# A mixture-of-experts layer: the gate's bias on VectorE, the dispatch table read a step a DMA, the last step projected like the others

### What is the reference?

```python
x = x + conv_ref(layernorm_c(x), ...)        # channel gate from a covariance square root
t = tokens(x)                                # per core: 4 images x 256 tokens, 64 channels
u = layernorm(t)
logits = einsum('bsd,de->bse', u, gate_w) + gate_b            # 16 experts
top_probs, top_idx = top_k(softmax(logits), 2)                # normalised to sum 1
dispatch = sum(one_hot(top_idx, 16) * top_probs[..., None])
h1 = einsum('bsd,edh->bseh', u, w1)                           # hidden 128
h2 = einsum('bsd,edh->bseh', u, w2)
expert_out = einsum('bseh,eho->bseo', silu(h1) * h2, w3)
out = t + einsum('bseo,bse->bso', expert_out, dispatch)
```

### What does the change do?

The bias matmuls of `logits` go; `search` adds the bias while it takes the logits out of PSUM. For the first pair, `logits` waits for the left and the right half of the turned tokens separately. The table is written by a DMA on ScalarE's queue instead of SyncE's, laid out in HBM so that one read serves both halves of the partitions. The first pair's steps 3 to 7 have a read each; its plain part is read behind the second pair's first two steps. GpSimd's order of scalings and weighings is changed. The last step of all is projected like the others into the accumulator; this is copied in two halves, each turned back by TensorE, and VectorE adds the residual.

```diff
-DISPATCH_PARTS = ((slice(3, 4), slice(4, 5), slice(5, EP), slice(0, PLAIN)), (slice(0, 1), slice(1, 2), slice(2, 4), slice(4, EP)))
+DISPATCH_PARTS = (tuple(slice(k, k + 1) for k in range(PLAIN, EP)) + (slice(0, PLAIN),), (slice(0, 1), slice(1, 2), slice(2, 4), slice(4, EP)))
-    dispatch = nc.dram_tensor("dispatch", (PAIRS, E, J, P), F32, kind="Internal").ap()
-    dispatch_v = dispatch.rearrange("n (k two) j p -> two n k (j p)", two=2)
+    dispatch = nc.dram_tensor("dispatch", (PAIRS, 2, EP, J, P), F32, kind="Internal").ap()
+    dispatch_v = dispatch.rearrange("n two k j p -> n two (k j p)")
...
 sync:
-                    for two in range(2):
-                        sp.dma_start(disp[halves[two], q, own, :], dispatch_v[two, q, own, :].partition_broadcast(HALF)).then_inc(disp_in[q][i][two], 16)
-            write_table(0)
-            read_table(0, (0, 1, 2, 3))
-            write_table(1)
-            read_table(1, (0, 1, 2, 3))
+                    k = own.stop - own.start
+                    sp.dma_start(disp[:, q, own, :].rearrange("p k t -> p (k t)"), dispatch_v[q, :, own.start * TOK:own.stop * TOK].unsqueeze(1).broadcast_to([2, HALF, k * TOK])).then_inc(disp_in[q][i], 16)
+            read_table(0, range(EP - PLAIN))
+            read_table(1, (0, 1))
+            read_table(0, (EP - PLAIN,))
+            read_table(1, (2, 3))
...
 gpsimd:
             for n in range(4, EP):
                 scale(n)
+            scale(8)
+            scale(9)
             weigh(0)
             weigh(1)
+            scale(10)
             add(1)
-            scale(8)
-            scale(9)
             weigh(2)
+            scale(11)
             add(2)
-            scale(10)
-            scale(11)
             scale(12)
...
 scalar:
             def keep_dispatch(q):
                 act.wait_ge(dispatch_T, q + 1)
                 nc.scalar.activation(dT[:, q, :], dispatch_psum, ACT.Copy).then_inc(dT_kept, 1)
+                act.wait_ge(dT_kept, q + 1)
+                act.dma_start(dispatch[q].rearrange("two k j p -> (two k j) p"), dT[:, q, :]).then_inc(dispatch_out[q], 16)
...
-            act.wait_ge(projected, scaled(STEPS - 2))
-            nc.scalar.activation(acc[:, 1, :], acc_psum[1][:, :], ACT.Copy).then_inc(acc_kept, 1)
-            act.wait_ge(last_left, 1)
-            nc.scalar.activation(o_buf[:, 1, 0:J * C // 2], ps_last[0][:, 0:J * C // 2], ACT.Copy).then_inc(o_left, 1)
+            act.wait_ge(projected, scaled(STEPS - 1))
+            for own, kept in zip(columns, (acc_left, acc_right)):
+                nc.scalar.activation(acc[:, 1, own], acc_psum[1][:, own], ACT.Copy).then_inc(kept, 1)
...
 vector:
+                dve.wait_ge(gb_in, 16)
                 if c == 0:
                     for i in range(2):
-                        last = nc.vector.tensor_copy(lg[:, c, i::2, :], bank[6 + i][:, 0:J // 2 * E].rearrange("p (j e) -> p j e", e=E))
+                        last = nc.vector.tensor_tensor(lg[:, c, i::2, :], bank[6 + i][:, 0:J // 2 * E].rearrange("p (j e) -> p j e", e=E),
+                                                       gb[:].unsqueeze(1).broadcast_to([P, J // 2, E]), ALU.add)
...
-            dve.wait_ge(last_right, 1)
-            nc.vector.tensor_copy(o_buf[:, 1, J * C // 2:], ps_last[1][:, 0:J * C // 2]).then_inc(o_right, 1)
+            for i, (turned, done) in enumerate(((last_left, o_left), (last_right, o_right))):
+                own = slice(i * J // 2 * C, (i + 1) * J // 2 * C)
+                dve.wait_ge(turned, 1)
+                nc.vector.tensor_tensor(o_buf[:, 1, own], ps_last[i][:, 0:J // 2 * C], xs[:, 1, own], ALU.add).then_inc(done, 1)
...
 tensor:
-                pe.wait_ge(gb_in, 16)
                 if c == 0:
                     pe.wait_ge(conv1_kept, PAIRS)
                     pe.wait_ge(pooled_kept, PAIRS)
-                    pe.wait_ge(xst_left, 1)
-                    pe.wait_ge(xst_right, 1)
...
-                if c == 0:
-                    for h, part in enumerate(halves):
-                        first_row = slice(part.start, part.start + 1)
-                        nc.tensor.matmul(bank[6 + h][:, 0:J // 2 * E], ones[first_row, :], gb[first_row, :].unsqueeze(1).broadcast_to([1, J // 2, E]),
-                                         start=True, stop=False)
-                    for j in range(J):
-                        part = halves[j % 2]
-                        last = nc.tensor.matmul(logits_psum(c, j), xst[part, c, j * P:(j + 1) * P], gw[part, :], start=False, stop=(j >= J // 2))
...
+                for j in range(J):
+                    if c == 0 and j % 2 == 0:
+                        pe.wait_ge((xst_left, xst_right)[j // 2], 1)
+                    part = halves[j % 2] if c == 0 else halves[0]
+                    last = nc.tensor.matmul(logits_psum(c, j), xst[part, c, j * P:(j + 1) * P], gw[part, :], start=True, stop=True)
...
-            for i in range(2):
-                residual_last(i)
-            project_last(0)
-            untranspose_last()
-            project_last(1)
+            project(STEPS - 1)
+            untranspose_last(0)
+            untranspose_last(1)
```

More of the change, by code:

```diff
@@ L145, in build @@
         first = sb("first", [P, PAIRS, 2, J, E])
-        dtok = sb("dtok", [P, PAIRS, E, J])
+        dtok = sb("dtok", [P, PAIRS, 2, EP, J])
         dT = sb("dT", [E * J, PAIRS, P])
@@ L190, in build @@
         dispatch_out = sems("dispatch_out", PAIRS)
-        disp_in = [[sems(f"disp_in{q}_{i}_", 2) for i in range(len(DISPATCH_PARTS[q]))] for q in range(PAIRS)]
+        disp_in = [sems(f"disp_in{q}_", len(DISPATCH_PARTS[q])) for q in range(PAIRS)]
         h1_made, h2_made, silu_done, hidden_made, xd_made = sem("h1_made"), sem("h2_made"), sem("silu_done"), sem("hidden_made"), sem("xd_made")
         y_made, y_kept, weighed, summed = sem("y_made"), sem("y_kept"), sem("weighed"), sem("summed")
-        projected, acc_kept, acc_T, last_left, last_right = sem("projected"), sem("acc_kept"), sem("acc_T"), sem("last_left"), sem("last_right")
+        projected, acc_kept, acc_left, acc_right, acc_T, last_left, last_right = sem("projected"), sem("acc_kept"), sem("acc_left"), sem("acc_right"), sem("acc_T"), sem("last_left"), sem("last_right")
         o_half, o_made, o_left, o_right = sem("o_half"), sem("o_made"), sem("o_left"), sem("o_right")
@@ L265, in _ @@
             sp.dma_start(w3[:, :, :], ffn_w3.rearrange("e h o -> h e o")).then_inc(w3_in, 16)
-            def write_table(q):
-                sp.wait_ge(dT_kept, q + 1)
-                sp.dma_start(dispatch[q].rearrange("e j p -> (e j) p"), dT[:, q, :]).then_inc(dispatch_out[q], 16)
             def read_table(q, parts):
@@ L327, in weights @@
                 pool.wait_ge(first_weighed, 2 * (c + 1))
-                nc.gpsimd.tensor_tensor(dtok[:, c].rearrange("p e j -> p j e"), first[:, c, 0], first[:, c, 1], ALU.add).then_inc(dispatch_made, 1)
+                nc.gpsimd.tensor_tensor(dtok[:, c].rearrange("p two k j -> p j k two"), first[:, c, 0].rearrange("p j (k two) -> p j k two", two=2),
+                                        first[:, c, 1].rearrange("p j (k two) -> p j k two", two=2), ALU.add).then_inc(dispatch_made, 1)
             def arrive(q, k):
@@ L332, in arrive @@
                     if k == own.start:
-                        for two in range(2):
-                            pool.wait_ge(arrived[two], 16)
+                        pool.wait_ge(arrived, 16)
             def scale(n):
@@ L614, in search @@
                 dve.wait_ge(logits_made, c + 1)
+                dve.wait_ge(gb_in, 16)
                 if c == 0:
                     for i in range(2):
-                        last = nc.vector.tensor_copy(lg[:, c, i::2, :], bank[6 + i][:, 0:J // 2 * E].rearrange("p (j e) -> p j e", e=E))
-                else:
-                    last = nc.vector.tensor_copy(lg[:, c], bank[7][:, 0:J * E].rearrange("p (j e) -> p j e", e=E))
+                        last = nc.vector.tensor_tensor(lg[:, c, i::2, :], bank[6 + i][:, 0:J // 2 * E].rearrange("p (j e) -> p j e", e=E),
+                                                       gb[:].unsqueeze(1).broadcast_to([P, J // 2, E]), ALU.add)
+                else:
+                    last = nc.vector.tensor_tensor(lg[:, c], bank[7][:, 0:J * E].rearrange("p (j e) -> p j e", e=E),
+                                                   gb[:].unsqueeze(1).broadcast_to([P, J, E]), ALU.add)
                 last.then_inc(logits_kept, 1)
@@ L809, in transpose_dispatch @@
                 pe.wait_ge(logits_kept, q + 1)
-                nc.tensor.transpose(dispatch_psum, dtok[:, q, :, :].rearrange("p e j -> p (e j)"), ident[:]).then_inc(dispatch_T, 1)
+                nc.tensor.transpose(dispatch_psum, dtok[:, q].rearrange("p two k j -> p (two k j)"), ident[:]).then_inc(dispatch_T, 1)
             def expand(n):
@@ L852, in project @@
                 for e in range(2):
```

(8 more changed lines are left out.)

### What does the profiler show before the change?

How to read it: one execution, slowest core, us unless ns; L and a number is a source line. 1 busy time by engine, 2 the same in 40 slices (tenths; PEclk the granted TensorE clock), 3 DMA queues, 4 the chain that set the end, 5 groups by cost and what they waited for, 6 DMA issues and landing times.

```text
span 84.1 us, 1330 instructions; the slowest of 8 cores (81.5 to 84.1 us)
## 1 busy us (share of the span) xinstructions
PE 71.8 (85%) x400; PEld 36.2 (43%) x400; DVE 44.9 (53%) x175; ACT 31.9 (38%) x80; POOL 32.9 (39%) x58
## 2 busy tenths in 40 slices
PE   0039999976679999999697899999999999999980
PEld 0015766965448333363251334435244243452770
DVE  5598635426882978359516332735708438458010
ACT  6005523432120335653637024706636255055210
POOL 6156000220600260023635999999659930000000
PEclk9999999999999999999999999999999999999997
DMA  0312994810000000295997049699800000010002
GB/s 9 124 23 67 205 195 85 191 33 8 0 0 0 0 0 16 56 179 118 254 228 173 16 131 151 100 246 211 166 0 0 8 0 0 0 62 0 0 0 62
DMA packets 8295, 6.56 MB, mean 78 GB/s; under 512 B 3424, under 2 KB 6240, under 8 KB 8288
## 3 DMA queue, kind: packets, MB, share of 16 engines
q1 hardware_dynamic: 8288, 6.47, 36.5%
HBM read 6.14 MB, written 0.33 MB: 77 GB/s over the span
## 4 chain that ended last, share of the span: by engine, by line
PE 63%; DMA 15%; DVE 9%; SPq 3%; POOL 3%; issue 2%; ACT 1%; DVEq 0%; POOLq 0%
PE bank L818 14%; PE bank L853 13%; PE bank L826 12%; DMA disp<-dispatch 11%; PE bank L690 7%; SPq L277 3%; DMA xs<-in_x 3%; PE bank L823 2%; DMA dispatch<-dT 2%; PE bank L872 2%; PE bank L717 2%; PE bank L705 2%; POOL xd L345 2%; DVE stats L492 1%; DVE tn L519 1%
## 5 line engine op out<-in xcount | busy, mean ns | idle before, releaser
L651 DVE TENSOR_TENSOR g_buf<-s_buf,bank 128x512 f32<-128x512 f32 x32 | 22.0, 688 | 20.9 <-ACT s_buf L447 19.5
L818 PE MATMUL bank<-xst,w_in 64*128 64x512 f32 x64 | 32.6, 643 | 0.0
L447 ACT ACTIVATE s_buf<-bank 128x512 f32<-128x512 f32 x32 | 19.1, 597 | 22.9 <-PE bank L818 22.7
L826 PE MATMUL bank<-xd,w_in 64*128 64x512 f32 x52 | 23.5, 605 | 0.8 <-POOL xd L345 0.8
L345 POOL TENSOR_TENSOR xd<-xst,disp 128x512 f32<-128x512 f32 x13 | 16.3, 1271 | 10.7 <-DMA disp<-dispatch 9.1
L818 PEld LDWEIGHTS bank<-xst,w_in 64*128 64x128 f32 x64 | 11.9, 199 | 11.4 <-issue 11.1
L853 PE MATMUL bank<-g_buf,w 128*64 128x512 f32 x48 | 11.6, 605 | 0.0
L826 PEld LDWEIGHTS bank<-xd,w_in 64*128 64x128 f32 x52 | 8.7, 186 | 5.1 <-issue 2.8
L823 PE MATMUL bank<-xst,w_in 64*128 64x512 f32 x12 | 8.2, 816 | 0.0
L705 PE MATMUL bank<-ident,xn 128*128 128x128 f32 x4 | 1.8, 461 | 5.6 <-DVE xn L552 5.6
L853 PEld LDWEIGHTS bank<-g_buf,w 128*64 128x64 f32 x48 | 2.9, 136 | 8.0 <-DVE g_buf L651 4.5
(11 more groups left out here) (122 smaller groups left out, 87.7 us busy)
## 6 DMA issues: line engine op xcount, KB each, us to landing
disp<-dispatch SPq DMA_DIRECT2D x4, 384.0 KB, 9.4
w_in<-in_L_ffn_w SPq DMA_DIRECT2D x4, 256.0 KB, 6.8
disp<-dispatch SPq DMA_DIRECT2D x8, 128.0 KB, 3.3
disp<-dispatch SPq DMA_DIRECT2D x2, 512.0 KB, 8.9
w<-in_L_ffn_w SPq DMA_DIRECT2D x1, 512.0 KB, 6.8
disp<-dispatch SPq DMA_DIRECT2D x2, 256.0 KB, 6.3
xs<-in_x SPq DMA_DIRECT2D x2, 128.0 KB, 2.1
out<-o_buf SPq DMA_DIRECT2D x1, 128.0 KB, 1.7
```

Source lines behind the costliest of these rows:

```text
L447: nc.scalar.activation(s_buf[:, done % S_BUFS, :], ps_h1[done % TRIPLE][:, :], ACT.Silu).then_inc(silu_done, 1)
L651: nc.vector.tensor_tensor(g_buf[:, n % G_BUFS, e, :], s_buf[:, done % S_BUFS, :], ps_h2[done % TRIPLE][:, :], ALU.mult).then_inc(hidden_ma ...
L818: nc.tensor.matmul(ps_h1[done % TRIPLE][:, :], w_in[halves[1 - e], k, e, :], xst[halves[1 - e], q, :], start=True, stop=True).then_inc(h1_ ...
L826: nc.tensor.matmul(ps_h2[done % TRIPLE][:, :], w_in[own, k, e, :], xd[own, (scaled(n) - 1) % XD_BUFS, :], start=True, stop=True).then_inc( ...
```

### How long did it take before?

| | |
|---|---|
| time, median of 3 (lowest to highest) | 84.78 us (84.64 to 85.4) |
| the profiled execution's own time, and its span | 85.95 us, 84.1 us |
| spans of the 8 cores | 81.5 to 84.1 us |
| TensorE (PE) matmuls busy | 71.8 us, 85% of the span |
| VectorE (DVE), ScalarE (ACT), GpSimd (POOL) busy | 44.9, 31.9, 32.9 us |
| TensorE waits behind 26 us | 0.8 (GpSimd, xd), 0.5 (ScalarE, dT), 0.2 (GpSimd, dtok) |
| DMA share and rate from 41 to 46 us | 0.99, 217 GB/s |
| first pair's last table read in the chain | from 36.03 us, 8.97 us long |
| one scaling on GpSimd (L345), 13 of them | 1271 ns |
| projections of two steps (L853 x8) in the chain | 1.87 us |
| ScalarE's copy of the second accumulator (L473) | 0.60 us |
| VectorE's last copy to o_buf (L684) | 0.29 us |

### Did it help?

Slower: a run takes 65.2% more time than it did.

| | before | changed |
|---|---|---|
| time, median of 4 (lowest to highest) | 85.09 us (84.64 to 85.5) | 140.73 us (139.35 to 141.28) |
| ratio, 95% interval | | 1.6516 (1.6348 to 1.6685) |
| spans of the 8 cores in the profiled execution | 81.5 to 84.1 us | 136.3 to 139.5 us |
| TensorE waits for GpSimd's scaled tokens | 0.8 us | 40.2 us |
| TensorE matmuls busy | 71.8 us | 87.5 us |

What follows compares the result with a forecast made beforehand. TensorE was taken to set the time from about 25 us on. Savings of 1.1 + 0.36 + 0.83 + 0.8 = 3.1 us, with 0.2 us kept back, gave 81.9 us against 84.78 us, range 80.9 to 83.5 us.

Steps and rivals of the forecast that it cites:

- The step that failed: Middle, table reads: one 256 KB read per step at 217 GB/s lands about every 1.2 us, matching GpSimd's 1.27 us scaling.
- The way to a slower kernel: Steps 3 to 9: smaller reads land late, GpSimd holds TensorE, plain part follows pair 1's table; 86.0 us, chance 0.04.
- Logits without their bias matmuls: Start: bias matmuls go and two of four logits run during the right half's xst copy; about 1.1 us saved.
- 0.2 us was kept back: Start: reserve of 0.2 us, as matmuls at 27 to 30 us ran at half speed and may not get fast sooner.
- Bias matmul of the second pair: Second pair's logits: this matmul leaves TensorE's stream, saving about 0.36 us up to the next one.
- The 0.83 us that TensorE waited for step 5's scaled tokens: Middle: a read per step and an earlier table remove this wait whole, saving 0.83 us.
- The write's issue on ScalarE: Middle, table write: issue of some 0.6 us falls where TensorE has buffered work, so nothing was charged.
- The end: Last projection and turning back: 3.28 us in sequence becomes about 2.5 us with overlapped half copies and turns; 0.8 us saved.

### Why was the prediction wrong?

**The main cause.** The change merged the two DMAs for the two halves of the partitions into one and put the dimension of 2 outermost. Each read of the table then ran on 2 of the 16 DMA engines: a share of 0.13 and 52 GB/s, where the kernel before had 0.99 and 217 GB/s from 41 to 46 us. The 4.2 MB of the two tables, which had come in two bursts of about 13 us (33 to 46 and 47 to 60 us), need 80 us at that rate (an estimate, 4.2 MB at 52 GB/s). With that form put into the kernel before, alone, it took 145.99 us; with it taken out of the changed kernel, alone, that took 86.46 us. In one DMA for both halves with 4 rows outermost the share was 0.25 and the time 108.08 us, with 16 rows 0.92 and 89.66 us. The packets under way at a time were 2, 4 and, most often, 16. So it is the count of the outermost dimension, and not the merging, the queue or the order.

The page "DMA: Bandwidth & Descriptors" of the Trainium skill states this rule in its section "Why a DMA increments its semaphore by 16 and not by 1": a DMA runs on the largest number of engines up to 16 that divides the slowest dimension (leaving out those of size 1) of both access patterns. For the three forms here that gives 2, 4 and 16 engines; the trace agrees, with shares of 0.13, 0.25 and 0.92 and with the 2, 4 and 16 packets under way.

**How 4 MB on two engines become 56 us.** GpSimd waited 56.3 us for the rows to scale with, and TensorE 40.2 us for GpSimd's scaled tokens, against 0.8 us before. And TensorE's matmuls were busy for 87.5 us instead of 71.8, though there were fewer of them (378 records against 400): the granted clock was 0.50 (1.2 GHz) in the long waits and for some time behind them. 39.4 us of waits and 15.7 us of slower matmuls make 55.1 us, of a difference of the spans of 55.4 us.

**The step that failed.** The prediction took the rate of the old form of the read, 217 GB/s, for the new form, and so had the 256 KB of a step land every 1.2 us, as fast as GpSimd scales. The rate belonged to a pattern with 64 rows outermost. With 2 outermost the rate was 52 GB/s, and from 53 to 74 us GpSimd's scalings started 5.2 us apart. The way to a slower kernel was named rightly in kind (the reads land late and GpSimd holds TensorE at each step), but it was priced at 86.0 us, and slower by over 1% was given 4 in 100; the form `[2, HALF, k * TOK]` of the read had no term in the sum.

**The other steps.** They can be judged from the traces, as the rest of the kernel kept its work.

- Logits without their bias matmuls, half of them ahead of the second copy of the turned tokens (xst): 1.1 us forecast. Before, they ended 1.76 us behind the copy of the right half of xst (at 26.78 and 25.02 us), now 0.70 us (at 26.13 and 25.43 us): 1.06 us. That was right. Whether it reaches the end is another matter: 0.2 us was kept back for the slow pace of TensorE's first matmuls. With two reads a part and the old order of reads, on a core without disturbance in either execution, 0.9 us of it was given back, as the full pace of the matmuls came 1 us later than before although the work began earlier. From the first expert matmul to the first projection two cores of the kernel before took 6.4 and 7.05 us; the slowest core of the changed kernel took 6.7 us, and the one with two reads and the old order 7.3 us. Between 25 and 31 us the profile prints a granted clock of 1.00, so the traces don't show what sets that moment, and it stays open.
- Bias matmul of the second pair, 0.36 us: it went, and was lost again, as step 3's scaled tokens came later. With two reads a part and the old order, that step's rows landed 0.7 us later than before although their read was issued 0.74 us earlier. Why isn't shown; all eight cores read at that time.
- The 0.83 us that TensorE waited for step 5's scaled tokens, taken off whole: this was a misreading even for the kernel before. The wait stood on one core of eight, the slowest of that execution (84.1 us); the seven others, with spans of 81.5 to 83.1 us, had no such wait. That execution took 85.95 us, and the wait was taken off a median of 84.78 us. What it could give was at most the distance to the next core, and only in executions where a core has it.
- The write's issue on ScalarE, 0.6 us forecast and hidden: it took 0.47 us, and TensorE's wait for ScalarE's turned table went from 0.5 to 0.6 us. Right, near enough.
- The new order of the reads and of GpSimd's work, for which the sum had no term of its own: together they cost about 2 us (86.46 us with them, 84.49 us without, each with two reads a part). The plain part's 768 KB no longer fill the time in which the second table is being made, and stand ahead of the rows for step 10.
- The end: 0.8 us forecast, 0.83 us measured (3.31 to 2.48 us). Right, and the one gain that was seen to stay. On the core without disturbance, with two reads a part and the old order, the last full group of projections began 0.7 us later than before (74.59 against 73.89 us) and the last store was issued 0.1 us earlier (79.33 against 79.45 us).

With two reads a part and the old order, what is left of the change was worth 1.1% (0.0 to 2.1%), not the 3.4% of the forecast.

### What carries over to other kernels?

Before a rate seen in a profile is used for a changed DMA, compare the outermost dimensions of both access patterns, and not only bytes and number of issues: merging two transfers over [64, ...] into one over [2, 64, ...] halves the issues and takes 14 of 16 engines away. In a profile this looks like a steady low DMA share while an engine waits for a landing, near a simple fraction of 16, and issues that take microseconds. And a wait on the slowest of eight cores is to be looked up on the other seven before it is counted.

### What was unexpected of the hardware?

- Two engines of a core moved 52 GB/s and four 99 GB/s, about 25 GB/s each; sixteen, where the share was 0.92 to 0.99, moved 195 to 245 GB/s, 12 to 16 GB/s each. So with all eight cores reading, the rate per engine falls by a third to a half when all of them work, and from 4 to 16 engines the rate grew 2 to 2.5 times and not 4 times. (A repeat of one HBM row in all these reads; other patterns weren't tried.)
- An issue of a read on SyncE's queue took 0.59 us in the median with 64 rows outermost. With 2 it took 4.6 us and at most 14.7 us in the changed kernel, and 1.2 us and at most 9.0 us in the kernel before with this form alone. There the second table's write, issued behind such reads, took 11.24 us to issue and landed 29.6 us behind the issue's start.
- A wait of 20 us left TensorE at a granted clock of 0.50, and the next four records of 512 columns took 2.17 us instead of 1.22. The Trainium skill's page "TensorE: Matmul & The Clock Gate", section "Part 1: The HAM clock gate (the "warmup" mystery)", tells of a clock that falls when the engine idles; the trace agrees, and the matmuls' busy time here was 15.7 us longer in all, of the 55 us.
